# Token numbers of expert places by one-hot matmuls instead of scatters, in a decoder layer with a routed feed-forward stage

**Trace summary.** How to read it: one execution, slowest core, us unless ns; L and a number is a source line. 1 busy time by engine, 2 the same in 40 slices (tenths; PEclk the granted TensorE clock), 3 DMA queues, 4 the chain that set the end, 5 groups by cost and what they waited for, 6 DMA issues and landing times.

```text
span 1250.4 us, 43310 instructions
## 1 busy us (share of the span) xinstructions
PE 1170.1 (94%) x19108; PEld 793.7 (63%) x19108; DVE 836.8 (67%) x1472; ACT 642.0 (51%) x942; POOL 758.0 (61%) x720
## 2 busy tenths in 40 slices
PE   4789999999999999999999999999999986779998
PEld 4456666666767676767676767676767565545555
DVE  4658685858686867686767676767676775633437
ACT  3325655656565656565656565656565545523310
POOL 1435666767676766676666767576767637663224
PEclk8799999999999999999999999999999998879999
DMA  8010101010201010101010101010101226037537
GB/s 308 3 43 2 45 2 51 3 60 6 66 13 58 17 45 9 53 17 53 18 53 17 54 17 45 9 53 17 53 17 53 92 77 137 3 116 236 166 118 237
DMA packets 39276, 76.32 MB, mean 61 GB/s; under 512 B 3906, under 2 KB 15540, under 8 KB 39092
## 3 DMA queue, kind: packets, MB, share of 16 engines
q1 hardware_dynamic: 34308, 60.20, 15.1%
q0 software_dynamic: 4784, 13.35, 3.8%
HBM read 56.90 MB, written 16.64 MB: 59 GB/s over the span
## 4 chain that ended last, share of the span: by engine, by line
PE 87%; POOL 3%; DVE 3%; DMA 2%; ACT 2%; issue 1%; SPq 0%; another core or an unknown queue 0%; POOLq 0%; ACTq 0%
PE psum L327 58%; PE psum L891 7%; PE psum L1006 6%; PE psum L991 5%; PE psum L909 2%; PE psum L868 2%; PE psum L860 2%; PE psum L936 1%; DMA bank<-in_L_attn_Wv 1%; POOL bank L1447 1%; PE psum L824 1%; PE psum L876 1%; DVE xT L1156 1%; ACT xT L1054 1%; PE psum L897 1%
## 5 line engine op out<-in xcount | busy, mean ns | idle before, releaser
L1447 POOL TENSOR_TENSOR bank<-prob,bank 128x1200 f16<-128x1200 f32 x128 | 314.8, 2470 | 184.8 <-ACT bank L1101 184.7
L1262 DVE TENSOR_REDUCE c_most<-psum 100x4 f32<-100x1444 f32 x128 | 211.5, 1652 | 14.3 <-PE psum L991 12.0
L327 PE MATMUL psum<-bank,cT 128*128 128x512 f16 (+1 forms) x864 | 198.7, 379 | 0.1
L327 PE MATMUL psum<-cT,bank 128*128 128x361 f16 x1152 | 195.3, 320 | 0.0
L1092 ACT ACTIVATE prob<-psum 128x1200 f32<-128x1200 f32 x128 | 150.0, 1172 | 65.8 <-PE psum L1006 55.4
L1101 ACT ACTIVATE bank<-prob 128x1200 f16<-128x1200 f32 x128 | 151.7, 1198 | 1.4
L327 PEld LDWEIGHTS psum<-cT,bank 128*128 128x128 f16 x1152 | 105.9, 98 | 64.9 <-DVE c_raw L1175 3.3
L1156 DVE TENSOR_TENSOR cv<-psum,cv 128x512 f16<-128x512 f32 x125 | 85.9, 687 | 86.7 <-ACT cv L1083 57.3
L327 PEld LDWEIGHTS psum<-bank,cT 128*128 128x128 f16 (+1 forms) x864 | 85.1, 101 | 88.2 <-issue 4.1
L1083 ACT ACTIVATE cv<-psum 128x512 f16<-128x512 f32 x96 | 57.4, 598 | 150.2 <-PE psum L327 148.6
L1210 DVE SCALAR_TENSOR_TENSOR bank<-psum,b_part,bank 128x361 f16<-128x361 f32 x128 | 74.4, 591 | 80.5 <-ACT bank L1069 80.5
(11 more groups left out here) (235 smaller groups left out, 1929.5 us busy)
## 6 DMA issues: line engine op xcount, KB each, us to landing
c_raw<-in_ctx SPq DMA_DIRECT2D x16, 960.0 KB
ys_scratch<-bank SPq DMA_DIRECT2D x29, 256.0 KB, 2.8
bank<-in_L_ffn_expert_w SPq DMA_DIRECT2D x7, 1024.0 KB, 9.3
y_kept<-x_scratch SPq DMA_DIRECT2D x14, 256.0 KB, 3.2
x_in<-in_x SPq DMA_DIRECT2D x16, 200.0 KB
x_scratch<-x_out SPq DMA_DIRECT2D x14, 200.0 KB
xn_scratch<-y_kept SPq DMA_DIRECT2D x10, 256.0 KB, 2.8
c_raw<-in_ctx SPq DMA_DIRECT2D x16, 123.0 KB
```

Source lines behind the costliest of these rows:

```text
L327: last = pe.matmul(out_ap, a(pa), b(pb), start=(i == 0 and j == 0), stop=(i == len(pairs) - 1 and j == 2))
L1262: dve.tensor_reduce(c_most[:, hf], score[0:L, :, 0:HC], AXIS.X, ALU.max).then_inc(max_done, 1)
L1447: pool.tensor_tensor(prob16[o % 2][:, (2 + part) * PT:(3 + part) * PT], prob[:, part], prob16[o % 2][:, part * PT:(part + 1) * PT], ALU.su ...
```

**Timings so far.**

| | us |
|---|---|
| median of 3 runs | 1252.71 |
| lowest, highest | 1251.29, 1253.57 |
| the profiled execution, its own time | 1252.16 |
| span of its profile | 1250.4 |
| busy in the span: TensorE (PE) | 1170.1 (94%) |
| VectorE (DVE) | 836.8 (67%) |
| GpSimd (POOL) | 758.0 (61%) |
| ScalarE (ACT) | 642.0 (51%) |

**Reference program.**

```python
x = x + self_attention(layernorm(x))            # 16 heads, causal
x = x + cross_attention(layernorm(x), ctx_768)  # 16 heads, 722 context rows
y = layernorm(x)
gates = softmax(y @ gate_w.T + gate_b)          # 8 experts
top_gates, top_idx = top_k(gates, 2)
expert_out = einsum('bsh,eoh->bseo', y, expert_w) + expert_b
x = x + (take(expert_out, top_idx) * top_gates[..., None]).sum(axis=2)
```

**Patch.** The places' token numbers are no longer scattered to DRAM and loaded back. VectorE builds one-hot rows of each pick's place within its tile (place_hot) and of its tile, times the token number (tile_hot), in three parts OH0, OH1 and OH2 of the last turn; 22 matmuls (RW) four steps after OH0 multiply them into a PSUM bank, which is cast to row_of. The scatters, the zeroing of the list, its load and SI are gone. FW72 and FW73 stand one step earlier, and the first two gathers (SG0, SG1) stand in the last turn's T3a step instead of the closing turn, the other two behind low3a as before.

```diff
-              17: ["RT03", "RP"], 18: ["FR"], 19: ["SC0"]}
+              17: ["RT03", "RP"], 18: ["FR"]}
 LAST_STEPS = [
-    ["low3a", "A0", "max_A0", "SC1", "FW00", "FW01"],
+    ["low3a", "A0", "max_A0", "FW00", "FW01"],
     ["B0", "max_B0", "low3b", "FW02", "FW03"],
-    ["MX0", "SC2", "FW10"],
-    ["T0a", "exp0a", "PV3", "FW11"],
-    ["T0b", "exp0b", "high0a", "FW12", "FW13"],
+    ["MX0", "OH0", "FW10"],
+    ["T0a", "exp0a", "PV3", "OH1", "FW11"],
+    ["T0b", "exp0b", "high0a", "OH2", "FW12", "FW13"],
     ["A1", "max_A1", "low0a", "high0b", "FW20", "FW21"],
-    ["B1", "max_B1", "low0b", "scale_heads", "FW22", "FW23"],
-    ["MX1", "SC3", "FW30", "FW31"],
+    ["B1", "max_B1", "low0b", "scale_heads", "RW", "FW22", "FW23"],
+    ["MX1", "FW30", "FW31"],
...
-    ["MX3", "SC9", "FW71"],
-    ["T3a", "exp3a", "SC10", "FW72", "FW73"],
+    ["MX3", "FW71", "FW72", "FW73"],
+    ["T3a", "exp3a", "SG0", "SG1"],
     ["T3b", "exp3b", "high3a", "PV2", "high3b", "PL"],
 ]
-END_STEPS = [["low3a", "SI", "SG0", "SG1", "SG2", "SG3", "low3b", "ST0", "ST1"]] + [
+END_STEPS = [["low3a", "SG2", "SG3", "low3b", "ST0", "ST1"]] + [
...
+        def dve_hot(dve, part):
+
+            def step(op, count):
+                op.then_inc(hot_step, 1)
+                dve.wait_ge(hot_step, count)
+
+            if part == 0:
+                over = [P, EARLY, SLOT_TILES]
+                numbers = tile_no[:].unsqueeze(1).to_broadcast(over)
+                dve.wait_ge(y_stored, 16 * EARLY)
+                dve.wait_ge(placed, 1)
+                step(dve.tensor_scalar(place_f[:], slot_f[:], 1.0 / P, 1.0, ALU.mult, ALU.add), 1)
+                for i in range(2):
+                    step(dve.tensor_tensor(tile_hot[:, i], place_f[:, i].unsqueeze(2).to_broadcast(over), numbers,
+                                           ALU.is_ge), 2 + 4 * i)
+                    step(dve.tensor_reduce(tiles_up[:, i], tile_hot[:, i], AXIS.X, ALU.add), 3 + 4 * i)
+                    step(dve.tensor_tensor(tile_hot[:, i], tiles_up[:, i].unsqueeze(2).to_broadcast(over), numbers,
+                                           ALU.is_equal), 4 + 4 * i)
+                    step(dve.tensor_tensor(tile_hot[:, i], tile_hot[:, i], token[:].unsqueeze(2).to_broadcast(over),
+                                           ALU.mult), 5 + 4 * i)
+                step(dve.scalar_tensor_tensor(place_f[:], tiles_up[:], -float(P), slot_f[:], ALU.mult, ALU.add), 10)
+            else:
+                over = [P, EARLY, P]
+                dve.tensor_tensor(place_hot[:, part - 1], place_f[:, part - 1].unsqueeze(2).to_broadcast(over),
+                                  place_no[:].unsqueeze(1).to_broadcast(over), ALU.is_equal).then_inc(hot_ready, 1)
...
-        def pool_scatter(pool, t):
-
-            n = tile_rows(t)[1]
-            if t == 0:
-                pool.wait_ge(placed, 1)
-                pool.wait_ge(place_consts, PLACE_CONSTS)
-                pool.wait_ge(slots_zeroed, 16)
-            for i in range(2):
-                pool.indirect_dma_start(ids_dram[:, :], bass.IndirectOffsetOnAxis(ap=slot_i[0:n, i, t:t + 1], axis=0),
-                                        token[0:n, t:t + 1], None).then_inc(scattered[t % 4], 16)
-
...
                 pool.wait_ge(chunk_out, its[B - 1].done("FW73"))
-                pool.wait_ge(chunk_out, its[B].done("SI"))
+                pool.wait_ge(chunk_out, its[B - 1].done("RW"))
...
-            all_scattered(sp)
-            sp.dma_start(slot_rows, ids_dram.rearrange("(j p) o -> j (p o)", p=P)).then_inc(ids_loaded, 16)
...
-            elif kind == "SI":
-                pe.wait_ge(ids_loaded, 16)
-                last = pe.transpose(f[:, 0:SLOT_TILES], slot_rows, ident[0:SLOT_TILES, 0:SLOT_TILES])
+            elif kind == "RW":
+                for i in range(2):
+                    pe.wait_ge(hot_ready, i + 1)
+                    for t in range(EARLY):
+                        rows = slice(0, tile_rows(t)[1])
+                        last = pe.matmul(f[:, 0:SLOT_TILES], place_hot[rows, i, t], tile_hot[rows, i, t],
+                                         start=i + t == 0, stop=i + t == EARLY)
...
-            dve.memset(y_kept[:, 0], 0.0).then_inc(ring_zeroed, 1)
```

More of the change, by code:

```diff
@@ L87 @@
 CHUNKS = ("X1T", "X2T", "SQ", "SK", "CQ", "SV", "SO", "OP", "TT", "TP")
-CHUNK_KINDS = ("CX", "CK", "CV", "SS", "SP", "MX", "PV", "BV", "FX", "FG", "FW", "FL", "FR", "ST", "SI", "GT", "BS")
+CHUNK_KINDS = ("CX", "CK", "CV", "SS", "SP", "MX", "PV", "BV", "FX", "FG", "FW", "FL", "FR", "ST", "RW", "GT", "BS")
 def is_chunk(name):
@@ L119 @@
 GATE_EXTRA = {10: ["FS10"], 11: ["FN10"], 12: ["FX10"], 13: ["FL10"], 14: ["RT00", "RE0"], 15: ["RT01"], 16: ["RT02"],
-              17: ["RT03", "RP"], 18: ["FR"], 19: ["SC0"]}
+              17: ["RT03", "RP"], 18: ["FR"]}
 LAST_STEPS = [
-    ["low3a", "A0", "max_A0", "SC1", "FW00", "FW01"],
+    ["low3a", "A0", "max_A0", "FW00", "FW01"],
     ["B0", "max_B0", "low3b", "FW02", "FW03"],
-    ["MX0", "SC2", "FW10"],
-    ["T0a", "exp0a", "PV3", "FW11"],
-    ["T0b", "exp0b", "high0a", "FW12", "FW13"],
+    ["MX0", "OH0", "FW10"],
+    ["T0a", "exp0a", "PV3", "OH1", "FW11"],
+    ["T0b", "exp0b", "high0a", "OH2", "FW12", "FW13"],
     ["A1", "max_A1", "low0a", "high0b", "FW20", "FW21"],
-    ["B1", "max_B1", "low0b", "scale_heads", "FW22", "FW23"],
-    ["MX1", "SC3", "FW30", "FW31"],
-    ["T1a", "exp1a", "SC4", "TT", "FW32"],
-    ["T1b", "exp1b", "high1a", "PV0", "SC5", "FW33", "FW40"],
+    ["B1", "max_B1", "low0b", "scale_heads", "RW", "FW22", "FW23"],
+    ["MX1", "FW30", "FW31"],
+    ["T1a", "exp1a", "TT", "FW32"],
+    ["T1b", "exp1b", "high1a", "PV0", "FW33", "FW40"],
     ["A2", "max_A2", "low1a", "high1b", "TP", "FW41"],
     ["B2", "max_B2", "low1b", "FW42", "FW43"],
-    ["MX2", "SC6", "FW50", "FW51"],
-    ["T2a", "exp2a", "SC7", "GZ", "FW52", "FW53"],
-    ["T2b", "exp2b", "high2a", "PV1", "SC8", "FW60", "FW61"],
+    ["MX2", "FW50", "FW51"],
+    ["T2a", "exp2a", "GZ", "FW52", "FW53"],
+    ["T2b", "exp2b", "high2a", "PV1", "FW60", "FW61"],
     ["A3", "max_A3", "low2a", "high2b", "FW62", "FW63"],
     ["B3", "max_B3", "low2b", "FW70"],
-    ["MX3", "SC9", "FW71"],
-    ["T3a", "exp3a", "SC10", "FW72", "FW73"],
+    ["MX3", "FW71", "FW72", "FW73"],
+    ["T3a", "exp3a", "SG0", "SG1"],
     ["T3b", "exp3b", "high3a", "PV2", "high3b", "PL"],
@@ L171 @@
     [f"ST{j}" for j in range(SLOT_TILES)])
-FFN_KINDS = ("FS", "FN", "FX", "FL", "FG", "FW", "FR", "RT", "RE", "RP", "PL", "SC", "SI", "SG", "ST", "SM", "BV", "GZ", "EB", "G3", "GT", "BS")
+FFN_KINDS = ("FS", "FN", "FX", "FL", "FG", "FW", "FR", "RT", "RE", "RP", "PL", "OH", "SG", "ST", "SM", "BV", "GZ", "EB", "G3", "GT", "BS", "RW")
 class Iteration:
@@ L348, in build_layer @@
         xn_dram = nc.dram_tensor("xn_scratch", (EARLY_ROWS, D), F32, kind="Internal").ap()
-        ids_dram = nc.dram_tensor("ids_scratch", (SLOTS, 1), F32, kind="Internal").ap()
         ys_dram = nc.dram_tensor("ys_scratch", (SLOTS, D), F32, kind="Internal").ap()
@@ L370, in build_layer @@
         token, row_of = sb("token", [P, EARLY]), sb("row_of", [P, SLOT_TILES], mybir.dt.int32)
-        slot_rows = y_kept[0:SLOT_TILES, 3, 0:P]
+        kept16 = y_kept[:].bitcast(F16).rearrange("p i d -> p (i d)")
+        place_hot = kept16[:, 0:2 * EARLY * P].rearrange("p (i t s) -> p i t s", i=2, t=EARLY)
+        tile_at = 2 * EARLY * P
+        tile_hot = kept16[:, tile_at:tile_at + 2 * EARLY * SLOT_TILES].rearrange("p (i t j) -> p i t j", i=2, t=EARLY)
         route_all = sb("route_all", [P, 5 * TILES * E])
@@ L381, in build_layer @@
         picked16 = sb("picked16", [P, EARLY + 1, E], F16)
-        steps, tile_no, upto = sb("steps", [P, EARLY]), sb("tile_no", [1, SLOT_TILES]), sb("upto", [P, E, E])
+        steps, tile_no, upto = sb("steps", [P, EARLY]), sb("tile_no", [P, SLOT_TILES]), sb("upto", [P, E, E])
         first_of = sb("first_of", [P, EARLY, E])
@@ L388, in build_layer @@
         slot_i = sb("slot_i", [P, 2, EARLY], mybir.dt.int32)
+        place_no = sb("place_no", [P, P])
+        tiles_up, place_f = sb("tiles_up", [P, 2, EARLY]), sb("place_f", [P, 2, EARLY])
         g_pick, g_part = sb("g_pick", [P, 2, EARLY, E]), sb("g_part", [P, 2, EARLY])
@@ L397, in build_layer @@
         y_stored = sem("y_stored")
-        ids_loaded = sem("ids_loaded")
         e_loaded = [sem(f"e_loaded{e}") for e in range(E)]
@@ L409, in build_layer @@
         place_step, experts_ready = sem("place_step"), sem("experts_ready")
-        ring_zeroed, slots_zeroed = sem("ring_zeroed"), sem("slots_zeroed")
-        scattered = [sem(f"scattered{i}") for i in range(4)]
+        hot_step, hot_ready = sem("hot_step"), sem("hot_ready")
         slots_loaded = [sem(f"slots_loaded{i}") for i in range(4)]
@@ L435, in load_y @@
             sp.wait_ge(x2_stored, 16 * ((at + n - 1) // L + 1))
-            if t == 0:
-                sp.wait_ge(slots_zeroed, 16)
             if 2 <= t < EARLY:
```

(17 more changed lines are left out.)

**Outcome.** New time over old: 0.997, so close to no change.

The changed kernel took 1249.58 us (median of 11 runs, 1245.95 to 1251.80), the kernel before 1253.09 us beside it: a ratio of 0.997, 95% interval 0.9958 to 0.9982, so 2.3 to 5.3 us faster. The forecast was 1248.1 us, 4.6 less than the median of 1252.71 known then. The profiled execution took 1248.17 us.

A forecast was written before the change was run, and what follows sets the result against it. The prediction took waits at the last turn's head and end as the limit, with TensorE gapless from the first expert product to 1210. Sum: 0.9 - 0.3 + 4.0 = 4.6 us faster, so 1248.1 us, range 1244.5 to 1251.3.

The forecast's parts named there:

- The head: Start of the last turn: VectorE reaches the reduction of A1 near 1047.4 instead of 1048.31 us, 0.9 us won.
- TensorE's 2.59 us wait for GpSimd: Head of the last turn, before PV3: GpSimd's share stands behind four scatters; without them the 2.59 us wait goes.
- what the one-hot rows cost: VectorE at the last turn's head: OH0 4.3 us, OH1 and OH2 1.6 us each, 7.5 us in all.
- The rival that was named: Head: VectorE behind GpSimd, or filler copies stopping TensorE's ring, lose 5 to 7 us, 1254 us; no separate chance given.
- The middle: Last turn between its head and its end: the forecast gave no term for it.
- two places: The head and the end of the last turn, where the change was said to act.
- The matmuls RW: Last turn: 22 small matmuls mostly fill TensorE's wait for the maxima of B1; 0.3 us charged.
- FW72 and FW73 ahead of T3a: Near the last turn's end: moving these two ahead of T3a costs some 0.6 us.
- The end: Closing turn: gather 2 moves from 1101.38 to about 1096.8, 4.6 us, the first expert product as much; 4.0 left net.
- The idle stretch left the clock low again: First expert product: half clock (4.61 us) expected again after the idle stretch; a sooner rise would give up to 2 us more.

**Why the sum came out and three of its steps did not.**

In what follows A0 to A3 and B0 to B3 are TensorE's score products of the last turn, for four groups of heads with either half of the context rows; "A0 to B1" is the time from the first product of the one to that of the other, in one trace of each kernel.

The forecast was 4.6 us faster, and 3.5 were measured (2.3 to 5.3 by the interval). The main cause of the gain is that the scatters are gone, in two ways: their small transfers no longer hold up the other engines in the middle of the last turn, and the first gathers no longer wait for the last of them. With 12 of the 22 scatters put back alone, writing to a scratch that nobody reads, the kernel took 1253.22 us, 3.6 more than the changed one's 1249.58, and the gain was gone; the same 12 with 2 rows each took 1250.13. With the first gathers put back behind GpSimd's low part (FW72 and FW73 too where they had been), and the matmuls kept, it took 1252.16. A collision that the change brought with it hides a third gain of 4.7 us.

*The head: 0.9 us won was forecast, 4.6 were lost (A0 to B1 20.5 us before, 25.1 after).* This step failed. It was right that TensorE's 2.59 us wait for GpSimd would go, and nearly right what the one-hot rows cost while VectorE has SBUF to itself: their first part took 4.6 us for an estimate of 4.3, the second 1.60 us for 1.6. What it missed is what GpSimd does once it is free. Its two shares of 2.45 us each start at 1029.63 instead of 1032.54 and 1037.45, and fall on VectorE's placement: two multiplications with both inputs in SBUF took 2.20 and 2.11 us instead of 0.25, 3.8 us together, right in the chain to B0. Later the third part of the one-hot rows took 3.29 us instead of 1.60 in the same way, and GpSimd's pair beside it 7.17 instead of 4.90. With GpSimd held back until the placement was done, the multiplications took 0.25 us each and the kernel 1244.91 us. The two collisions are the whole miss: 3.8 us in the placement (A0 to B0) and 1.7 in the third part of the one-hot rows are 5.5, the distance from 0.9 won to 4.6 lost. The second of them was in every kernel with the change that was run, A1 to B1 took 7.9 us in all five against 4.4 before, and was not taken away by itself. The trace of the kernel before held a sign of such collisions: just ahead of the last turn a VectorE operation on 88 elements took 2.33 us, from 1017.51, while a share of GpSimd of 2.45 us ran from 1017.29. The Trainium skill, page "SBUF — State Buffer", section "SBUF: two separate sides", says that VectorE and GpSimd have a port pair in common, and that when VectorE's instruction has two inputs in SBUF and GpSimd's reads SBUF too, the one that starts first holds the pair to its end and the other stands still. The traces agree, the two multiplications ending at 1032.2 and 1034.6 us, GpSimd's pair halfway through at 1032.1 and at its end at 1034.5. The rival that was named, VectorE standing behind GpSimd at a price of 5 to 7 us, happened in good part: 4.6 us were lost, more of them in the placement than in the one-hot rows. It did not decide the time because of the next point.

*The middle: nothing was forecast, 6.3 us were won (B1 to A3 29.9 us before, 23.7 after).* The forecast summed two places and took the stretch between them as unchanged. The trace of before had shown the gaps there, idle time of TensorE put down to "issue" (2.61 us) and of ScalarE to "remote" (2.56 us), and the forecast does not mention them. They belong to the scatters: B1 to A3 took 28.3 to 33.9 us in the three traces with scatters of full size in it and 23.7 to 25.1 in the four with none there or with small ones. That it is the transfers and not the issue is shown by the same 12 scatters with 2 rows each instead of 128: 1250.13 us against 1253.22. That they work through the instruction fetches is argued, not shown: a packet of instructions took 2.3 to 2.7 us on average beside the scatters, 1.0 to 1.2 without them and 1.1 in the turns before (133 packets from 100 to 1018 us), and the idle time carries no releaser among the engines. But gap and packet do not fit one to one. In the kernel before, TensorE's gap of 2.61 us ran from 1073.01 to 1075.62, and the slow packet from 1071.0 to 1073.9: they overlap, but TensorE went on only 1.7 us after it. The page "Runtime: NRT & Kernel Launch" of the Trainium skill, section "Instruction fetch mechanics", says that each engine draws its instructions in blocks of 16 KiB over a DMA queue of its own, at a cost that is mostly hidden. The packets here are of that size (5 of 0.08 MB), and without full scatters TensorE had no idle time without a releaser between 1056 and 1088 us, which agrees; beside full scatters it had.

*The matmuls RW: 0.3 us forecast.* The 22 matmuls took 0.77 us; the granted clock from 1056 to 1062 us was 0.63. What they cost by themselves was not tried.

*FW72 and FW73 ahead of T3a (the first turned scores of the last group): 0.6 us forecast.* This term was too small. From A3 to T3a's first product it took 9.5 us instead of 7.4, 2.1 more. FW71, FW72 and FW73 in a row took 2.77 us ahead of T3a, where FW71 alone had taken 1.06; the clock granted from 1086 to 1093 us was 0.50, against 0.76 before. With both moved back, together with the gathers, it took 7.6 us. What counts is GpSimd's low part, which gather 2 stands behind: it began 12.0 us after B3, with both moved back 10.4, and 11.1 in the kernel before. So the price was 1.6 us against that kernel and 0.9 against the one before, read from single traces.

*The end: 4.6 us forecast for gather 2, 4.0 net.* The net held. Counted from B3, gather 2 left 14.6 us later instead of 18.4, 3.8 sooner (at 1098.04 instead of 1101.38), and the first expert product came 19.2 us after B3 instead of 23.2. The idle stretch left the clock low again, as forecast, but not all through: the first product took 3.87 us at a granted clock of 0.70, against 4.61 at 0.57.

So the total lay 1.1 us from the measured gain because a loss of 4.6 us and a gain of 6.3, neither foreseen, nearly cancelled. That was luck. That the totals lie close says nothing for those two steps.

**What to carry to other kernels.**

Work taken off an engine lets what stands behind it start sooner: look at what the engine beside it is doing at that time, and whether both read SBUF, before the freed time is booked as a gain. Here one wait that kept GpSimd off VectorE's short chain was worth more than the whole change (4.7 against 3.5 us). And gaps in a trace that no engine ends, near many small DMA transfers, belong in the sum of a change that takes those transfers away, as here they were worth more than the stretches that the sum had priced. A run that keeps the issues but shrinks the transfers tells the two apart.

**What the runs showed of the hardware.**

Scatters of 128 rows of 4 bytes slow other traffic far beyond their own bytes. In the kernel before, the small load of the expert biases met them; DMA queues from 1073 to 1074 us:

```profile
q1 hardware_dynamic: 8, 0.02, 98.1%
q0 software_dynamic: 20, 0.00, 1.5%
```

These 8 packets took 0.981 x 16 us = 15.7 us, 2.0 us each; they are the worst of the load's 48, which took 0.5 us each on average (14.0% from 1071 to 1082 us). In the changed kernel the same load, without scatters beside it, from 1077 to 1080 us:

```profile
q1 hardware_dynamic: 48, 0.05, 6.8%
```

48 packets took 0.068 x 48 us = 3.3 us, 0.07 us each. The experiments bear it out: with the 12 scatters put back the load's packets took 0.5 us each (9.9% from 1080 to 1095 us), with 2 rows in each scatter 0.06 (1.0% from 1072 to 1090). The scatters themselves hardly show in the share of the DMA engines (0.9% from 1050 to 1095 us), so their cost can't be read from their own queue. And a short operation of VectorE stretched by GpSimd looks like nothing but a long operation: 2.20 us for 88 elements carries no idle time and no releaser; only its own size beside others of its kind gives it away.
